# GpSimd's sum of a column group: two adds, one of them 1024 columns wide, in place of three

**Profile.** The page is one execution under the profiler, slowest core; times in us unless marked ns, Lnnn a source line. Parts: engine busy times, 40 slices in busy tenths (PEclk is TensorE's granted clock), DMA queues, the critical chain, the costliest instruction groups (busy, mean ns, idle before and its releaser), DMA issues.

```text
span 1847.9 us, 32969 instructions
## 1 busy us (share of the span) xinstructions
PE 1724.1 (93%) x6904; PEld 1292.0 (70%) x6904; DVE 1458.4 (79%) x4673; ACT 1360.8 (74%) x4479; POOL 1486.9 (80%) x1166
## 2 busy tenths in 40 slices
PE   0299999999999999999999999999999999999998
PEld 0177777777767777677767777677776777777775
DVE  1178888888878888888878888788887888888885
ACT  1168877887768777787768777787777877778784
POOL 7657899889887998878987898878987777777773
PEclk9999999999999999999999999999999999999999
DMA  2312111211111121121111111111211211111100
GB/s 71 99 73 75 46 47 60 73 49 47 58 50 60 57 60 49 43 75 52 46 54 64 51 52 60 45 63 60 60 45 48 73 43 44 57 58 51 32 1 0
DMA packets 68204, 99.29 MB, mean 54 GB/s; under 512 B 8642, under 2 KB 25570, under 8 KB 68099
## 3 DMA queue, kind: packets, MB, share of 16 engines
q1 hardware_dynamic: 59906, 94.11, 14.5%
q0 software_dynamic: 8192, 4.21, 2.6%
HBM read 92.00 MB, written 6.30 MB: 53 GB/s over the span
## 4 chain that ended last, share of the span: by engine, by line
PE 67%; DVE 11%; issue 8%; POOL 7%; ACT 3%; DMA 2%; SPq 1%; DVEq 1%; ACTq 0%; POOLq 0%
PE l_bank L719 10%; PE d_bank L731 10%; PE d_bank L732 9%; PE d_bank L733 9%; PE a_bank L733 9%; PE a_bank L731 9%; PE a_bank L732 9%; DVE mixed L615 9%; POOL pair L308 3%; POOL landing L300 3%; ACT scaled L423 2%; DMA xb<-x_rows 2%; POOL a_sum L308 1%; DVE sum L586 1%; PE l_bank L722 1%
## 5 line engine op out<-in xcount | busy, mean ns | idle before, releaser
L423 ACT ACTIVATE scaled<-a_bank,x_now 128x128 f32<-128x128 f32 x4096 | 1170.6, 373 | 373.5 <-PE a_bank L733 334.6
L615 DVE SCALAR_TENSOR_TENSOR mixed<-d_bank,x_now,scaled 128x128 f32<-128x128 f32 x4096 | 1136.6, 344 | 288.0 <-ACT scaled L423 267.8
L308 POOL TENSOR_TENSOR pair<-mixed 128x512 f32<-128x512 f32 x512 | 664.7, 1308 | 244.3 <-DVE mixed L615 231.4
L731 PE MATMUL a_bank<-w1h,p_hi 128*128 128x512 f32 x1024 | 507.9, 496 | 12.7 <-DVE p_lo L553 9.8
L731 PE MATMUL d_bank<-w1h,p_hi 128*128 128x512 f32 x1024 | 409.2, 400 | 31.2 <-DVE mixed L615 31.0
L733 PE MATMUL d_bank<-w1h,p_lo 128*128 128x512 f32 x1024 | 405.6, 396 | 0.0
L732 PE MATMUL d_bank<-w1l,p_hi 128*128 128x512 f32 x1024 | 405.2, 396 | 0.0
L733 PE MATMUL a_bank<-w1h,p_lo 128*128 128x512 f32 x1024 | 403.9, 394 | 0.0
L732 PE MATMUL a_bank<-w1l,p_hi 128*128 128x512 f32 x1024 | 403.3, 394 | 0.0
L308 POOL TENSOR_TENSOR a_sum<-pair 128x512 f32<-128x512 f32 x256 | 333.2, 1301 | 20.1
L300 POOL DMA_INDIRECT landing<-in_tbl,ids_now x256 | 250.3, 978 | 54.2 <-issue 35.9
(11 more groups left out here) (85 smaller groups left out, 581.1 us busy)
## 6 DMA issues: line engine op xcount, KB each, us to landing
xb<-x_rows SPq DMA_DIRECT2D x320, 256.0 KB
landing<-in_tbl,ids_now POOLq DMA_INDIRECT x256
x_rows<-x_t SPq DMA_DIRECT2D x32, 128.0 KB, 2.4
x_rows<-x_t SPq DMA_DIRECT2D x32, 64.0 KB, 3.6
landing<-in_wt SPq DMA_DIRECT2D x1, 512.0 KB, 6.6
e_ring<-in_wt SPq DMA_DIRECT2D x1, 512.0 KB, 11.5
w<-in_w_pairs SPq DMA_DIRECT2D x1, 256.0 KB, 3.2
mixed<-in_w_swapped SPq DMA_DIRECT2D x1, 256.0 KB, 2.9
```

The costliest lines, as they stand in the source:

```text
L308: nc.gpsimd.tensor_tensor(out_, in0, in1, ALU.add).then_inc(pool_summed, 1)
L423: last = nc.scalar.activation(scaled[:, at % (2 * HALF), h * N:(h + 1) * N], a_bank[bank(par, at, A_BANKS)[0]][:, h, :], ACT.Copy, scale=x ...
L615: last = nc.vector.scalar_tensor_tensor(out=mixed[:, slot, cols], in0=d_bank[bank(par, at, D_BANKS)[0]][:, h, :], scalar=x_now[:, par, j, ...
L731: nc.tensor.matmul(o, p_hi[:, par, cols], hi, start=True, stop=False)
```

**Starting point.**

| what | value |
|---|---|
| time, median of 3 runs | 1850.54 us (1849.88 to 1851.49) |
| the profiled execution: time, span | 1849.7 us, 1847.9 us |
| granted TensorE clock, mean | 0.995 of full speed |
| TensorE matmuls busy | 1724.1 us (93%) |
| GpSimd busy | 1486.9 us (80%) |
| VectorE busy | 1458.4 us (79%) |
| ScalarE busy | 1360.8 us (74%) |
| GpSimd `pair` adds, 128x512, 512 of them | 664.7 us, mean 1308 ns |
| GpSimd `a_sum` adds, 128x512, 256 of them | 333.2 us, mean 1301 ns |
| GpSimd `a_fold` adds, 128x1024, 64 of them | 153.9 us, mean 2405 ns |

**Computes.**

```python
e = stack([tbl_f[ids[:, f]] for f in range(32)], axis=1)   # (1024, 32, 32)
x0, prev = e, e
for W in filters:                                          # two layers, 128 outputs each
    z = einsum('bhd,bmd->bhmd', x0, prev).reshape(b, h * m, d)
    prev = relu(einsum('bpd,pn->bnd', z, W[0]))
    outs.append(prev)
feat = concatenate(outs, axis=1).sum(axis=-1)              # (1024, 256)
h = relu(concatenate([feat, dense_ctx], axis=1) @ W_top1 + b_top1)
y = relu(h @ W_top2 + b_top2) @ W_top3
```

**Patch.** GpSimd waits until VectorE has filled all four buffers of a column group, adds buffers 0 and 1 to buffers 2 and 3 in one 1024-column operation, and adds the two halves of the result. Before, it added buffers 0 and 1 after the second was filled, 2 and 3 after the fourth, and then the two results. The counts of the semaphore `pool_summed` follow.

```diff
--- before.py
+++ after.py
@@ -44,7 +44,7 @@
 BASE_AT, Z_AT, SQUARE_AT, STACK_AT = 0, (1, 2, 4, 5), (6, 7), 9
 X_AT, P_AT, P_LO_AT, SUM1_AT, SUM2_AT, KEEP_AT = 5, 10, 11, 12, 13, 14
 L1_AT = (0, 1, 0, 1, 0, 1, 0, 1, 1)
-POOL_OPS = 3 * DG + 2
+POOL_OPS = 2 * DG + 2
 AHEAD_FROM = 2
 SQUARES = 2
 
@@ -315,13 +315,11 @@
                     if ahead and (k, j) == (AHEAD_FROM, 2):
                         pool.wait_ge(ids_moved, b + 3)
                     ring = HALF * (j % 2)
-                    at = 3 * j
-                    for half in range(2):
-                        pool.wait_ge(d_added, PAIRS * t + HALF * j + 2 * half + 2)
-                        if half == 0:
-                            wait(pool, pool_summed, pool_steps(t, at))
-                        add(pair[:, half, :], mixed[:, ring + 2 * half, :], mixed[:, ring + 2 * half + 1, :])
-                    pool.wait_ge(pool_summed, pool_steps(t, at + 2))
+                    at = 2 * j
+                    pool.wait_ge(d_added, PAIRS * t + HALF * (j + 1))
+                    wait(pool, pool_summed, pool_steps(t, at))
+                    add(pair[:, :, :], mixed[:, ring:ring + 2, :], mixed[:, ring + 2:ring + 4, :])
+                    pool.wait_ge(pool_summed, pool_steps(t, at + 1))
                     add(a_sum[:, j, :], pair[:, 0, :], pair[:, 1, :])
                     if ahead and (k, j) == (AHEAD_FROM, 1):
                         free_landing(b + 2)
@@ -330,9 +328,9 @@
                         gather(b + 2, at_slot.get((k, j), ()))
                     if k == 0 and late:
                         gather(b + 1, at_slot.get((k, j), ()))
-                pool.wait_ge(pool_summed, pool_steps(t, 3 * DG))
+                pool.wait_ge(pool_summed, pool_steps(t, 2 * DG))
                 add(a_fold[:, :, :], a_sum[:, :, 0:2 * N], a_sum[:, :, 2 * N:4 * N])
-                pool.wait_ge(pool_summed, pool_steps(t, 3 * DG + 1))
+                pool.wait_ge(pool_summed, pool_steps(t, 2 * DG + 1))
                 wait(pool, combined, t - 1)
                 add(a_part[:, par, :, :], a_fold[:, :, 0:N], a_fold[:, :, N:2 * N])
 
@@ -502,7 +500,7 @@
                     nc.scalar.activation(h1h[:, c, cols], product, ACT.Relu, bias=bt1_sb[:, c:c + 1])
                     nc.scalar.activation(h1[:, c, cols], product, ACT.Relu,
                                          bias=bt1_sb[:, c:c + 1]).then_inc(tower_out, 1)
-                act.wait_ge(pool_summed, pool_steps(T - 1, 3 * DG))
+                act.wait_ge(pool_summed, pool_steps(T - 1, 2 * DG))
                 for c in range(H2 // P):
                     step += 1
                     act.wait_ge(tower_done, step)
@@ -605,8 +603,8 @@
                     slot = at % (2 * HALF)
 
                     if g == 0:
-                        wait(dve, pool_summed, pool_steps(t, 3 * j - 4) if j >= 2 else
-                             0 if starts else pool_steps(t - 1, 3 * j + 8))
+                        wait(dve, pool_summed, pool_steps(t, 2 * j - 3) if j >= 2 else
+                             0 if starts else pool_steps(t - 1, 2 * j + 5))
                     dve.wait_ge(d_done, PAIRS * t + at + 1)
                     dve.wait_ge(a_scaled, PAIRS * t + at + 1)
                     for h in range(HG):
```

**Effect.** Run time went up by 0.82%.

The changed kernel takes 1865.91 us (1864.92 to 1866.16, 4 runs) against 1850.49 us of the kernel before in the same session: a ratio of 1.0082, 95% interval 1.0064 to 1.0099, or 15.4 us slower. The span of the profiled execution grew from 1847.9 to 1864.3 us, and the mean granted clock of TensorE stayed at 0.995.

A forecast was written before the change was run, and what follows sets the result against it. The prediction took TensorE to set the pace, with GpSimd's saving off the path and its added latency within slack. The terms summed to 0 us, giving 1850.5 us, no change, in a range of 1847.5 to 1855.

The forecast's parts named there:

- GpSimd would have less work: A column group's three adds fall from 3.87 to 3.69 us, saving GpSimd some 0.7 us a tile, off the path.
- The ring of buffers would come free later, within slack: Where GpSimd isn't behind, mixed buffers come free 1.1 us later; in a tile with gathers 3.0 of 4.1 us slack stay.
- I expect no contention: VectorE's own operations take 1.12 us for four, during GpSimd's 1024-column fold as after it, so no contention was expected.
- TensorE was taken for the only pace-setter: Where the change acts, 412 to 518 us, TensorE sets the pace: busy 104.97 of 106 us, GpSimd 96.00.
- The way to slower that was named: At seven batch edges and the tail, thin slack costs TensorE 1.1 us each: about 9 us, 1859.5 us; slower's chance 0.10.

**Why the prediction was wrong.**

The main cause of the loss: GpSimd's last add of a column group, which makes `a_sum`, now starts some 1.2 us later and runs at the time of VectorE's once-a-tile sum (`sum <- a_part, sum`), and the two don't run together. The sum went from 695 to 1314 ns, and TensorE's idle time ahead of the `d_bank` matmuls, nearly all of it waits for VectorE, from 31.2 to 46.7 us, as much as the measured 15.4 us (1850.49 to 1865.91).

- **GpSimd would have less work: right.** The three adds of a column group were to fall from 3.87 to 3.69 us, some 46 us in all. The pair and a_sum adds fell from 664.7 + 333.2 to 614.7 + 335.3 us, by 47.9 us, and none of it shortened the kernel.
- **The ring of buffers would come free later, within slack: right, as far as it was tested.** In every column group the add that frees the buffers had ended at least 1.2 us before VectorE's first write into them (1.7 us before the change). With the late wide adds kept and the sum alone reading one operand from PSUM (a `d_bank` in place of the running sum, which that kernel leaves out), the kernel took 1853.29 us: 2.5 us above the kernel before (interval 0.4 to 3.9) is left for the later release and all else.
- **"I expect no contention": the step that failed.** The prediction put nothing for it in its sum of 0 us. It rested on VectorE's operations taking 1.12 us for four both during and after a 1024-column GpSimd add. Those were `mixed` operations, with one operand in PSUM, and they are unslowed in the changed kernel as well (343 ns). The once-a-tile sum has both operands in SBUF, and the row was no evidence for it. In most tiles of the kernel before it stood 0.43 us behind the end of GpSimd's `a_sum` add, and a delay of the size that the prediction itself named, 1.1 us, was enough to put that add on top of it. With one operand taken from PSUM instead, the sum took 681 ns in the midst of the add. With the three narrow adds of before, merely begun as late, it took 1354 ns and the kernel 1867.78 us.
- **TensorE was taken for the only pace-setter: too coarse.** It is busy 104.97 of 106 us in a typical stretch, but at the end of most pairs of tiles it already waited for VectorE, 0.51 us, before the change. The banks restart their order with each pair of tiles (the kernel's own formula for the wait gives a distance of 2 groups for the first two groups of a pair, 5 for the third and 3 for all others), so the first `d_bank` matmul of a pair has to wait for the bank of group 14 of the tile before, two groups back and not three; the sum runs just ahead of that group's operations. There a VectorE delay passes straight to TensorE: a wait of 0.51 us became 1.14 us, and the waits at the ends of all pairs went from 12.1 to 29.3 us, while others grew shorter by 1.6 us. Between the two tiles of a pair TensorE waited for nothing at this matmul in either kernel, so the delay vanished there, and some 40 us of longer sums cost only 15 us.
- **The way to slower that was named** (1.1 us at the seven batch edges and in the tail, 1859.5 us) was not the one that came. The ends of pairs that are batch edges did grow by some 0.5 to 1.0 us each, 6.6 us in all, which is near what it named; but the other 10.6 us stand at the ends of pairs inside the batches, and both come of a longer VectorE operation, not of buffers that are late.

What stands behind the sum's length: in the changed kernel 55 of the 56 two-operand sums started inside a GpSimd add, from 0.14 to 1.90 us after its start, and all 55 ended 0.55 us after its end; with the three narrow adds begun late, all 55 did as well (0.55 to 0.56 us). The `a_sum` adds that were met took 1.29 to 1.30 us, no longer than in the kernel before. That is a wait for the whole instruction and no sharing. The Trainium skill, on the page "SBUF — State Buffer", section "Who interferes with whom", states the rule: "A DVE instruction with two SBUF inputs contends with a GpSimd instruction that reads SBUF", and one with at most one SBUF input, outside the two-port modes, doesn't. The traces agree on both: 1314 ns for the sum with two SBUF operands, 681 ns with one of them in PSUM, each started inside a GpSimd add.

**What to carry to other kernels.**

Before GpSimd's work is moved by even a microsecond, list the VectorE operations that read only SBUF, with their distance in the timeline to the nearest GpSimd add: with the sum 0.43 us behind an add, an add that came some 1.2 us later cost 0.8% of the kernel. Where they collide, move the VectorE operation to where GpSimd gathers or waits: with the sum moved behind VectorE's next group of `mixed` operations and the change kept, the kernel took 1844.28 us, 0.34% less than before. Part of that is not the collision: the sum no longer stands ahead of the operations for which TensorE waits at the end of a pair. An engine that is busy 93% of the time can still be waiting for another at one place in each loop, and that place has no slack.

**What the runs showed of the hardware.**

The wait goes in both directions: the second to come waits. In the kernel before, in the tiles of the last two batches, which have no gathers, VectorE's sum came first and GpSimd's add paid, 1.67 us in place of some 1.30. GpSimd then still waited 1.00 us for VectorE before its next add, so that the longer add delayed nothing there:

```profile
1678.93 0.69 DVE L586 SCALAR_TENSOR_TENSOR sum<-a_part,sum 128x512 f32<-128x512 f32 x1
...
1679.10 1.67 POOL L308 TENSOR_TENSOR pair<-mixed 128x512 f32<-128x512 f32 x1 [0.59 <-DVE mixed L615]
1681.77 1.27 POOL L308 TENSOR_TENSOR pair<-mixed 128x512 f32<-128x512 f32 x1 [1.00 <-DVE mixed L615]
```

The Trainium skill says this in the same section of "SBUF — State Buffer": "Issue order, not op shape, decides who blocks"; the trace agrees, with 1.67 us here and 1.31 us for VectorE's sum in the changed kernel.

A VectorE operation with only one input, in SBUF, was held as well: the first step of the sum in a batch (a `TENSOR_SCALAR`, 420 ns alone, where the two-input sum takes 695) took 1023 ns in the changed kernel, and all eight of them ended 0.28 to 0.29 us after a GpSimd add. A gather issued by GpSimd did not hold the sum: at 411.87 us in the kernel before it ran inside one, in 0.68 us. The reverse did happen: in the changed kernel all 42 gathers that began while the sum was running or held took 1.23 to 1.27 us and ended 0.83 to 0.87 us after it, and the 150 others (those of the first two batches, issued ahead of the tiles, left out) took 0.94 to 0.97 us.
